# Splitting low-rank factors in bulk, with 96-row products, in a fused recurrence and feed-forward kernel

### What does this kernel compute?

```python
# x, ctx: (16, 256, 512) float32; _layernorm over the last axis, eps 1e-5
k, v, w, u = _layernorm(x), ctx, -exp(time_decay), time_first
aa = bb = 0; pp = -1e38                       # a step for each of the 256 tokens
    ww = u + kt; q = maximum(pp, ww); e1 = exp(pp - q); e2 = exp(ww - q)
    y_t = (e1 * aa + e2 * vt) / (e1 * bb + e2)
    ww2 = pp + w; q2 = maximum(ww2, kt); e1b = exp(ww2 - q2); e2b = exp(kt - q2)
    aa, bb, pp = e1b * aa + e2b * vt, e1b * bb + e2b, q2
x = x + y
x1 = _layernorm(x)
w_up = ((w_up_q - 7.5) * repeat(w_up_scale, 64, axis=1)).T        # (512, 2048)
y1 = x1 @ w_up + b_up + x1 @ w_up_lora_a @ w_up_lora_b            # rank 16
x2 = relu(y1)
w_down = ((w_down_q - 7.5) * repeat(w_down_scale, 64, axis=1)).T  # (2048, 512)
y2 = x2 @ w_down + b_down + x2 @ w_down_lora_a @ w_down_lora_b
out = x + y2
```

### What does the change do?

The stacked factors get 96 rows: the columns hold three copies of the up factor and three of the down factor, and the rows come in two versions, with zeros where the other factor's rows stand, so one column tile serves both products. The 2048 columns are loaded and split in four cuts of 512. The split columns lie in the low parts' tiles 12 to 15 of the down weights, which are written later. ScalarE casts each cut and VectorE subtracts one block of 32 rows. The raw factors lie in buffers of x and of the residual, whose uses wait for the splits. `stats1(1, SECOND)` moves from behind the first half's attention loop to ahead of it.

```diff
@@ -25,9 +25,12 @@
 JT = PAIR // P
 NB = D // BLOCK
 DB = KT * (P // BLOCK)
-LORA = 3 * RANK
-LORA_DN = 64
-LORA_ROWS = LORA_DN + LORA
+
+LORA = 6 * RANK
+LO = 2 * RANK
+DN = 4 * RANK
+CUTS = 4
+CUT = HID // CUTS
 
 
 BY_DVE = 1
...
@@ -92,9 +95,7 @@
         wq_up = sb("wq_up", [P, 2, D])
         wq_dn = sb("wq_dn", [P, 2, D])
         scales = sb("scales", [P, 4, NB + DB])
-        rows = sb("rows", [LORA_ROWS, D], F32R)
-        cols_raw = sb("cols_raw", [LORA_ROWS, 2, P])
-        cols_split = sb("cols_split", [LORA_ROWS, 2, P], F32R)
+        rows = sb("rows", [LORA, 2, D], F32R)
         bias_up = sb("bias_up", [P, HT])
         bias_dn = sb("bias_dn", [P, D])
         ident = sb("ident", [P, P])
...
@@ -111,7 +112,11 @@
         xin = sb("xin", [P, JT, D])
         mix = sb("mix", [P, JT, D])
         res = sb("res", [P, JT, D])
-        rows_raw = res[0:LORA_ROWS, 0, :]
+
+
+        rows_raw = xin[0:LORA, JT - 2:JT, :]
+        cols_raw = res[0:LORA, :, :]
+        cols = dn_lo[0:LORA, HT - CUTS:HT, :]
         st1 = sb("st1", [P, JT, BN])
         st2 = sb("st2", [P, JT, BN])
         mv1 = sb("mv1", [P, JT, 2])
...
@@ -226,7 +230,9 @@
                     sp.dma_start(wq_up[:, i % 2, :].bitcast(I32), q_up[i]).then_inc(qup_in[i % 2], 16)
                 else:
                     sp.dma_start(wq_dn[:, i % 2, :].bitcast(I32), q_dn[i]).then_inc(qdn_in[i % 2], 16)
-                    sp.dma_start(cols_raw[:, i % 2, :], lora_cols[i]).then_inc(col_in[i % 2], 16)
+
+            def load_cols(q):
+                sp.dma_start(cols_raw[:, q, :], lora_cols[q]).then_inc(col_in[q], 16)
 
             def load_mix(q, j):
                 sp.dma_start(mix[:, j, :], xt[q, j]).then_inc(x_mix[j], 16)
...
@@ -252,13 +258,19 @@
             load_weights(0)
             sp.dma_start(rows_raw, lora_rows).then_inc(lora_in, 16)
             load_v(0, FIRST, 0)
-            load_weights(1)
+            load_cols(0)
             for j in SECOND:
                 load_mix(0, j)
+            load_weights(1)
             load_v(0, FIRST, 1)
             load_weights(2)
             load_weights(3)
-            for j in range(JT):
+            for j in FIRST:
+                load_x(0, j)
+            for q in range(1, CUTS):
+                load_cols(q)
+            sp.wait_ge(rows_done, 2)
+            for j in SECOND:
                 load_x(0, j)
             sp.dma_start(bias_up[:], b_up).then_inc(bias_up_in, 16)
             sp.dma_start(bias_dn[:], b_dn.broadcast_to([P, D])).then_inc(bias_dn_in, 16)
...
@@ -368,6 +380,8 @@
 
             def residual(u, js, j):
 
+                if js == FIRST and j == 0:
+                    pool.wait_ge(cols_done, CUTS)
                 if js == ALL:
                     pool.wait_ge(stored[j], 16 * (u - 1))
                 else:
...
@@ -418,7 +432,6 @@
             ln2(0, FIRST)
             weight_scale(5)
             pool.wait_ge(bias_dn_in, 16)
-            pool.wait_ge(rows_done, 2)
             pool.wait_ge(wt_done, EARLY)
 
 
...
@@ -490,6 +503,10 @@
                 else:
                     nc.scalar.activation(dn_hi[:, i, :], weight_bank[n][:], ACT.Copy).then_inc(whi_done, 1)
 
+            def cols_split(q):
+                act.wait_ge(col_in[q], 16)
+                nc.scalar.activation(cols[:, q, :], cols_raw[:, q, :], ACT.Copy).then_inc(cols_hi, 1)
+
             def exp_k(j):
 
                 nc.scalar.activation(mix[:, j, :], mix[:, j, :], ACT.Exp, bias=shift1[:, j:j + 1],
...
@@ -532,6 +549,7 @@
             act.wait_ge(ln1_done, 1)
             exp_k(0)
             exp_k(1)
+            cols_split(0)
             act.wait_ge(par_done, 1)
             exp_scaled(0, FIRST, 0)
             kv_scaled(0, FIRST, 0)
...
@@ -577,6 +595,8 @@
                     kv_scaled(1, SECOND, (2, 5).index(i) * 2 + 1)
                 if i in (0, 1, 4):
                     exp_scaled(1, SECOND, (0, 1, 4).index(i) + i // 4)
+                if i in (0, 2, 3):
+                    cols_split((0, 2, 3).index(i) + 1)
                 if i in (8, 9):
                     for k in (2 * (i - 8), 2 * (i - 8) + 1):
                         norm_hi(1, SECOND, k, turn[k % 2])
...
@@ -638,27 +658,22 @@
 
             def split_rows():
 
+
+
                 dve.wait_ge(lora_in, 16)
-                nc.vector.tensor_copy(rows[:], rows_raw).then_inc(rows_hi, 1)
-                dve.wait_ge(rows_hi, 1)
-                for a in (0, LORA_DN):
-                    nc.vector.tensor_tensor(rows[a:a + 2 * RANK, :], rows_raw[a:a + 2 * RANK, :],
-                                            rows[a:a + 2 * RANK, :].bitcast(F32), ALU.subtract).then_inc(rows_lo, 1)
-                dve.wait_ge(rows_lo, 2)
-                for a in (0, LORA_DN):
-                    nc.vector.tensor_copy(rows[a:a + RANK, :], rows_raw[a:a + RANK, :]).then_inc(rows_done, 1)
-
-            def split_cols(i):
-
-                dve.wait_ge(col_in[i % 2], 16 * (i // 2 + 1))
-                if i >= 2:
-                    dve.wait_ge(wt_done, 2 * (i - 1))
-                nc.vector.tensor_copy(cols_split[:, i % 2, :], cols_raw[:, i % 2, :]).then_inc(cols_hi, 1)
-                dve.wait_ge(cols_hi, i + 1)
-                for a in (2 * RANK, LORA_DN + 2 * RANK):
-                    nc.vector.tensor_tensor(cols_split[a:a + RANK, i % 2, :], cols_raw[a:a + RANK, i % 2, :],
-                                            cols_split[a:a + RANK, i % 2, :].bitcast(F32),
-                                            ALU.subtract).then_inc(cols_done, 1)
+                for w in range(2):
+                    nc.vector.tensor_copy(rows[:, w, :], rows_raw[:, w, :]).then_inc(rows_hi, 1)
+                for w, a in ((0, 0), (1, DN)):
+                    dve.wait_ge(rows_hi, w + 1)
+                    low = rows[a:a + RANK, w, :]
+                    nc.vector.tensor_tensor(low, rows_raw[a:a + RANK, w, :], low.bitcast(F32),
+                                            ALU.subtract).then_inc(rows_done, 1)
+
+            def cols_lo(q):
+                dve.wait_ge(cols_hi, q + 1)
+                low = cols[LO:DN, q, :]
+                nc.vector.tensor_tensor(low, cols_raw[LO:DN, q, :], low.bitcast(F32),
+                                        ALU.subtract).then_inc(cols_done, 1)
 
             def weight_lo(n):
 
...
@@ -675,8 +690,6 @@
             def prepare_up(step):
 
                 weight_lo(EARLY + 2 * step)
-                if step + 3 < HT:
-                    split_cols(step + 3)
 
             def prepare_dn(step):
 
...
@@ -790,17 +803,16 @@
             stats1(0, FIRST)
             dequantise(0)
             split_rows()
+            stats1(1, SECOND)
             dve.wait_ge(par_done, 2)
             for c in range(KT):
                 denominator(0, FIRST, c)
                 invert(0, FIRST, c)
                 numerator(0, FIRST, c)
-                if c < 2:
-                    split_cols(c)
-            stats1(1, SECOND)
+                if c == 0:
+                    cols_lo(0)
             norm_stats(0, FIRST, acc)
             weight_lo(0)
-            split_cols(2)
             norm(0, FIRST)
             weight_lo(1)
             for k in range(KT):
...
@@ -813,6 +825,7 @@
             prepare(0)
             denominator(1, SECOND, 0)
             prepare_up(1)
+            cols_lo(1)
             invert(1, SECOND, 0)
             prepare_dn(1)
             numerator(1, SECOND, 0)
...
@@ -825,6 +838,7 @@
             prepare_dn(3)
             denominator(1, SECOND, 2)
             prepare_up(4)
+            cols_lo(2)
             invert(1, SECOND, 2)
             prepare_dn(4)
             numerator(1, SECOND, 2)
...
@@ -833,6 +847,7 @@
             prepare_dn(5)
             invert(1, SECOND, 3)
             prepare_up(6)
+            cols_lo(3)
             numerator(1, SECOND, 3)
             prepare_dn(6)
             prepare_up(7)
...
@@ -901,15 +916,15 @@
                 for k in range(KT):
                     nc.tensor.matmul(bank[:, k * P:(k + 1) * P], raw[:, k * P:(k + 1) * P], ident[:],
                                      start=(k == 0), stop=False, is_transpose=True, skip_group_check=True)
-                pe.wait_ge(cols_done, 2 * i + 2)
+                q = i // (HT // CUTS)
+                pe.wait_ge(cols_done, q + 1)
+                col = cols[:, q, (i % (HT // CUTS)) * P:(i % (HT // CUTS) + 1) * P]
                 if n % 2 == 0:
                     for k in range(KT):
-                        last = nc.tensor.matmul(bank[:, k * P:(k + 1) * P], rows[0:LORA, k * P:(k + 1) * P],
-                                                cols_split[0:LORA, i % 2, :], start=False, stop=(k == KT - 1),
-                                                skip_group_check=True)
+                        last = nc.tensor.matmul(bank[:, k * P:(k + 1) * P], rows[:, 0, k * P:(k + 1) * P], col,
+                                                start=False, stop=(k == KT - 1), skip_group_check=True)
                 else:
```

(14 more changed lines are left out.)

### Where does the old version spend its time?

The page is one execution under the profiler, slowest core; times in us unless marked ns, Lnnn a source line. Parts: engine busy times, 40 slices in busy tenths (PEclk is TensorE's granted clock), DMA queues, the critical chain, the costliest instruction groups (busy, mean ns, idle before and its releaser), DMA issues.

```text
span 864.5 us, 11028 instructions
## 1 busy us (share of the span) xinstructions
PE 812.6 (94%) x3856; PEld 656.9 (76%) x3856; DVE 476.5 (55%) x697; ACT 294.4 (34%) x492; POOL 313.9 (36%) x306
## 2 busy tenths in 40 slices
PE   3399899999999999999999999999999999999998
PEld 2277788878778787878788887878778787888886
DVE  6989879843960388333960388334951388320001
ACT  3265564333322432224322432234322332232221
POOL 5346563334332334215332334215332334214221
PEclk9999999999999999999999999999999999999999
DMA  6233350031000320032000320032000320010001
GB/s 206 61 103 102 98 175 13 1 122 62 13 1 0 123 71 0 0 110 72 12 0 0 125 69 0 0 119 63 12 0 0 122 72 0 0 49 1 0 1 49
DMA packets 28694, 43.80 MB, mean 51 GB/s; under 512 B 5648, under 2 KB 8464, under 8 KB 28672
## 3 DMA queue, kind: packets, MB, share of 16 engines
q1 hardware_dynamic: 28672, 43.51, 16.0%
HBM read 35.11 MB, written 8.39 MB: 50 GB/s over the span
## 4 chain that ended last, share of the span: by engine, by line
PE 47%; issue 26%; POOL 12%; DVE 10%; DMA 3%; ACT 1%; SPq 1%; POOLq 0%; DVEq 0%; ACTq 0%
PE acc L973 8%; PE acc L975 8%; PE acc L974 8%; POOL h_lo L382 7%; PE y L957 6%; PE y L959 6%; PE y L960 6%; POOL res L375 3%; DMA mix<-in_x 3%; DVE past L704 2%; DVE den L731 1%; DVE cols_split L659 1%; PE turn L942 1%; PE y L942 1%; PE turn L926 1%
## 5 line engine op out<-in xcount | busy, mean ns | idle before, releaser
L382 POOL TENSOR_TENSOR h_lo<-relu,h_hi 128x512 fp32r<-128x512 f32 (+1 forms) x137 | 165.0, 1204 | 320.6 <-ACT h_hi L530 320.6
L525 ACT ACTIVATE relu<-y,bias_up 128x512 f32<-128x512 f32 (+1 forms) x144 | 92.2, 640 | 409.4 <-PE y L960 364.0
L973 PE MATMUL acc<-dn_hi,h_hi 128*128 128x512 f32 x512 | 210.2, 411 | 13.7 <-POOL h_lo L382 9.0
L957 PE MATMUL y<-n_hi,up_hi 128*128 128x512 f32 (+1 forms) x576 | 215.7, 374 | 0.0
L960 PE MATMUL y<-n_hi,up_lo 128*128 128x512 f32 (+1 forms) x576 | 213.4, 370 | 0.0
L959 PE MATMUL y<-n_lo,up_hi 128*128 128x512 f32 (+1 forms) x576 | 213.2, 370 | 0.0
L975 PE MATMUL acc<-dn_hi,h_lo 128*128 128x512 f32 x512 | 203.7, 398 | 0.0
L974 PE MATMUL acc<-dn_lo,h_hi 128*128 128x512 f32 x512 | 203.3, 397 | 0.0
L973 PEld LDWEIGHTS acc<-dn_hi,h_hi 128*128 128x128 f32 x512 | 97.0, 189 | 40.9 <-POOL h_lo L382 14.3
L957 PEld LDWEIGHTS y<-n_hi,up_hi 128*128 128x128 f32 x576 | 108.7, 189 | 23.6 <-issue 2.7
L959 PEld LDWEIGHTS y<-n_lo,up_hi 128*128 128x128 f32 x576 | 108.7, 189 | 21.1
(11 more groups left out here) (86 smaller groups left out, 648.6 us busy)
## 6 DMA issues: line engine op xcount, KB each, us to landing
mix<-in_x SPq DMA_DIRECT2D x32, 256.0 KB, 3.7
xin<-in_x SPq DMA_DIRECT2D x32, 256.0 KB, 2.7
out<-res SPq DMA_DIRECT2D x32, 256.0 KB, 5.4
vin<-in_ctx_t SPq DMA_DIRECT2D x28, 256.0 KB, 3.5
wq_up<-in_q_up SPq DMA_DIRECT2D x16, 256.0 KB, 2.8
wq_dn<-in_q_dn SPq DMA_DIRECT2D x16, 256.0 KB, 2.8
vin<-in_ctx_t SPq DMA_DIRECT2D x8, 128.0 KB, 2.8
cols_raw<-in_lora_cols SPq DMA_DIRECT2D x16, 56.0 KB, 2.6
```

The costliest lines, as they stand in the source:

```text
L382: nc.gpsimd.tensor_tensor(h_lo[:, i % 2, cols], relu[:, cols], h_hi[:, i % 2, cols].bitcast(F32), ALU.subtract).then_inc(hlo_done, 1)
L525: nc.scalar.activation(relu[:, cols], y1[i % 2][:, cols], ACT.Relu, bias=bias_up[:, i:i + 1]).then_inc(relu_done, 1)
L957: nc.tensor.matmul(y1[i % 2][:, cols], up_hi[:, k, cut], n_hi[:, k, cols], start=(k == 0), stop=False)
L973: nc.tensor.matmul(acc[t][:], hi, dn_hi[:, i, :], start=(i == 0), stop=False)
```

### What were the times without the change?

| what | value |
|---|---|
| median of 3 runs | 865.4 us (864.15 to 866.88) |
| span of the profiled execution | 864.5 us |
| TensorE matmul busy | 812.6 us (94%) |
| VectorE busy | 476.5 us (55%) |
| ScalarE, GpSimd busy | 294.4 us, 313.9 us |
| 0 to 45 us: VectorE, TensorE busy | 36.48 us, 16.13 us |
| 70 to 90 us: VectorE, TensorE busy | 19.01 us, 17.97 us |
| 110 to 130 us: VectorE, TensorE busy | 14.29 us, 20.00 us |

### Faster or slower?

Faster: a run takes 1.6% less time than it did.

The kernel after takes 851.1 us (median of 4, 849.9 to 852.9) beside 865.1 us for the kernel before: a ratio of 0.9835, with a 95% interval of 0.9807 to 0.9863, or 14.0 us less. The range of the prediction, 855.0 to 862.8 us, lies above it.

What follows compares the result with a forecast made beforehand. In the hidden loop VectorE and TensorE were taken as close to equal, so only TensorE's waits could be gained; before it VectorE alone bounds. Loop 3 us plus prologue 3.7 us make 6.7 us off: 858.7 us, range 855.0 to 862.8 us.

Steps and rivals of the forecast that it cites:

- the loop was given 3 us: First half's hidden loop: 3 us gained, not 4.4, counting what remains hidden in pipelined matmuls.
- VectorE's freed time, 17 us: First half's hidden loop: 19.0 us of column subtractions and casts go, three bulk subtractions come, freeing about 17 us.
- 4.4 us of them: Hidden loop, TensorE's waits: 2.9 us for the columns' low part and some 1.5 us of other VectorE waits.
- the wait for the normalised tiles: Hidden loop: TensorE's 1.5 us wait, a chain from transposition to normalisation, should mostly stay.
- 96 rows instead of 48: TensorE's low-rank products in the hidden loop: same number of columns, so the same time.
- Ahead of the loop: 3.7 us forecast: Prologue before the hidden loop, where VectorE carries the path alone: 3.7 us off.
- three column splits: Before the loop: about 0.5 us off the first, 2.1 off the second; without the third, normalisation starts 1.1 us earlier.
- VectorE's idle spell of 1.91 us: Before the first product: it takes in the second half's statistics (1.28 us), if their tiles have landed.
- Moved to ScalarE, the casts: Hidden loop: the column factors' casts, 10 of 548 ns on VectorE, move to ScalarE, which has room.
- the later stages only shifted: Stages after the loop: bound by TensorE, they only shift in time.
- The delay by larger loads: Ahead of the attention loop: larger factor loads stall VectorE about 3 us, kernel 868 us; slower given 0.03.

### Why was the prediction wrong?

The direction was right and the size was not: 6.7 us were forecast, 14.0 us measured, from 865.1 to 851.1 us.

**The main cause.** In most steps of the first half's hidden loop VectorE set the pace. The change takes the split of the column factors, a cast and two subtractions per step, from its queue. Its busy time over the loop's fourteen weight steps fell from 67.0 to 47.9 us, and the stretch itself from 75.8 to 62.7 us. When spare work of the same shapes was put back on VectorE, with nobody waiting for its result, the kernel rose from 850.5 to 862.4 us. With VectorE freed and the products of the low-rank factors left at 48 rows it took 854.5 us, beside 866.3 us for the kernel before.

**The step that failed: the loop was given 3 us.** VectorE's freed time, 17 us, was sized well (19.1 us measured over the loop). But the gain was read from the list of TensorE's waits: 4.4 us of them were called removable and cut to 3 us, and 1.5 us more, the wait for the normalised tiles, were said to stay. With VectorE freed and the products still at 48 rows the stretch fell from 75.8 to 67.9 us, so 8.0 us came back, not 3. They are made up as follows:

- TensorE's idle time fell from 6.0 to 0.1 us. So 5.9 us came back where 3 were counted: neither the cut from 4.4 to 3 us nor the wait that should have stayed was borne out.
- TensorE's busy time fell from 69.8 to 67.8 us for the same 422 matmuls, which no list of waits shows. Most of it is the clock. Before, behind two waits of 0.94 and 1.02 us that ended at 61.6 and 63.3 us, the granted clock was 0.79 on average over 62 to 70 us: some 3.4 us at 1.2 instead of 2.4 GHz, or 1.7 us of work lost. With VectorE freed the clock was 1.00 over 60 to 70 us. Such a spell came later in the kernel after, too (0.83 over 140 to 150 us), as one more did before (0.96 over 160 to 200 us), so the profiled execution of before had two and that of after one. What brings a spell on is not shown: with 64 rows in the up product TensorE waited 3.7 us in all between 122 and 200 us, much as in the kernel after (3.6 us), and had none.

The steps themselves say more than the waits. Between the second and the eleventh weight step before (49.74 and 105.90 us) there are nine steps in 56.2 us, while a late step, with TensorE busy all through, takes 5.09 us, or 45.8 us for nine. The excess is 10.3 us. With VectorE freed and the products still at 48 rows the same nine steps took 48.0 us, an excess of 2.2 us with TensorE hardly ever idle, so these 2.2 us are work of its own that the late steps lack. The other 8.1 us were what could be had.

**The second step that failed: 96 rows instead of 48 were said to leave TensorE's time as it was.** The number of columns is the same, and the time is not. Around a product of 48 rows between matmuls of full height TensorE lost 0.36 us, half of it ahead and half behind. A step has two such products, and so a late step took 5.09 us with 48 rows, 4.37 us with 96, 4.36 us with 112, and 4.70 us with 64 rows in one product and 96 in the other. The Trainium skill, TensorEngine Tiling (Array Packing), section Key Properties, says that changing the tiling mode, and not just the tile, drains the TensorE. If products of up to 64 rows run in a mode of their own, the trace agrees: products of 48 and 64 rows pay, those of 96 and 112 do not. That a mode changes there is an inference. The runs show the price by the number of rows alone.

Over the loop the height was worth 5.2 us (67.9 to 62.7 us), of which only 1.9 us came in the nine steps between the second and the eleventh (48.0 to 46.1 us): there other waits took up most of it. At the end of the profiled executions it was 4.5 us (852.5 to 848.0 us). The timed ratios, 0.9864 with 48 rows and 0.9835 with 96, put it at 2.5 us, and their intervals overlap. Among executions with the same mean granted clock, 0.998, the kernel with 48 rows gained 10.2 us on the kernel before (854.7 beside 864.9 us) and the one with 96 rows 13.3 us (850.2 beside 863.4 us, on another chip), so the height is worth about 3 us there, from three or four executions of each. That the late step is shorter is shown. What it gives in the kernel's time is known only roughly.

**The two do not add up.** With products of 112 rows in the kernel before, the late step fell to 4.36 us, but the kernel took 867.1 us beside 866.3 us, and TensorE's wait for the columns rose from 2.9 to 7.9 us. The height gave nothing that can be seen in the time while VectorE was in the way.

**Ahead of the loop: 3.7 us forecast, 2.8 us measured.** VectorE carries this part alone, and the three column splits that it lost there were said to save 0.5, 2.1 and 1.1 us. The normalisation did start 3.5 us earlier (36.34 instead of 39.83 us). But its two instructions then took 1.72 us together, where they had taken 1.00 us. The first of them, 1.26 instead of 0.55 us long, now ran beside a multiplication on GpSimd. Before, GpSimd had ended just ahead of it. The timelines, of before:

```profile
38.61 1.04 POOL L391 TENSOR_TENSOR wq_dn<-wq_dn,scales 128x512 f32<-128x512 f32 x1
...
39.83 1.00 DVE L764 TENSOR_SCALAR mix<-xin,mv,rstd 128x512 f32<-128x512 f32 x2
```

and after:

```profile
36.27 1.04 POOL L405 TENSOR_TENSOR wq_dn<-wq_dn,scales 128x512 f32<-128x512 f32 x1
36.34 1.72 DVE L777 TENSOR_SCALAR mix<-xin,mv,rstd 128x512 f32<-128x512 f32 x2 [0.51 <-POOL rstd L372]
```

That GpSimd is the reason is read from this overlap and was not tried by itself. The overlap and the longer time go together in all eight traces: 1.71 or 1.72 us in the six kernels built on the one after, 1.00 us in the two built on the one before. The second half's statistics, moved ahead of the attention loop, were said to meet VectorE's idle spell of 1.91 us for free. They cost 0.8 us there (VectorE's first product of keys and values starts at 11.25 us, and at 10.44 us with the statistics put back behind the attention loop), of which 0.3 us reach the hidden loop. The idle spell was not what it had been: with the statistics put back it was 0.90 us, because the first product could start 0.95 us earlier than before (10.44 instead of 11.39 us). The time with them put back, 854.3 us (ratio 0.9851, 0.9831 to 0.9871), is not clearly another one.

**What held.** Moved to ScalarE, the casts cost little (0.9 us more busy time over the whole kernel), and the later stages only shifted: of the 16.5 us between the two spans, 15.9 us were there at the fourteenth weight step. The delay by larger loads, named as the way to a slower kernel with a stall of 3 us, stayed small: VectorE waited 0.60 us for the row factors (384 instead of 224 KB) ahead of the statistics.

### What carries over to other kernels?

When two engines share a loop, size the gain of freeing one from the length of whole steps against a step in which the other works without a gap, and not from the list of waits. Take off what the other engine has to do in those steps and not in the late one: here the excess was 10.3 us, of which 8.1 us came back. And look at the row count of small products that sit between full ones: here padding with zeros from 48 to 96 rows cost no columns and took 0.72 us off a late step. Free the engine that sets the pace first, because a gain on the other one does not show until then.

### What did the runs show that was not expected?

- A product of few rows between full ones costs TensorE some 0.35 us more at 48 or 64 rows than at 96 or 112, which do not differ, while it counts as busy all the time: the busy share hides it, and the spacing of the starts shows it.
- VectorE's subtractions of 16 by 128 in the loop took 674 ns on average before, and 709 ns in the spare work of the same shape, while three of 32 by 512 took 779 ns each after. Gathering four times the columns and twice the rows into one instruction cost about 0.1 us more.
